# Turning the loop of a state-space stage by two chunks, so that the next sequence's first fronts stand around the norm and the output

## The chip, the core and the metric

The kernel runs on one core of a Trainium2 chip. Its engines work side by side, each strictly in its own written order, and meet through semaphores: TensorE (PE: matrix products and transposes into eight PSUM banks), VectorE (DVE), ScalarE (ACT) and GpSimd (POOL, not used in the stage of this case). The metric is the device time of one execution in microseconds. A kernel's time is the median of several runs.

## What is computed

A stack of eight blocks works on 8 sequences of 512 tokens with 128 features. The seventh is a state-space block (Mamba-2 style), and only it is touched. Cut to what matters (4 heads of 64, inner width 256, state size 128):

```
u      = layer_norm(x)
xn     = rms_norm(u) * norm_w
z, xBC, dt = split(xn @ in_proj)                 # widths 256, 512, 4
xBC    = silu(causal_conv4(xBC) + conv_b)        # x-part 256, B 128, C 128
dt     = softplus(dt + dt_bias);   dA = -exp(A_log) * dt
# scan over time: state = exp(dA) * state + dt * B xs^T ;  y = C . state
y      = (y + D * xs) * silu(z)                 # xs: the first 256 of xBC
out    = x + u + (rms_norm(y) * gnorm_w) @ out_proj
```

The scan is done by chunks: inside a chunk, y comes from a matrix of decays exp(sum of dA between two tokens) times C B^T, masked to the past; across chunks, a state is faded and added to.

## The kernel before

The function `ssd_stage` handles one sequence per pass of a loop, in four chunks of 128 tokens (`TILES` = 4). Each engine has its own program with a loop over the sequences (`Fori(0, SEQS - 1)` and a last pass written out, `more` = False). While pass s computes sequence s, it also prepares the channels of sequence s + 1. The pieces, by their names in the code:

- `outer.scale` (L311, VectorE): the rows of the input norm, `xin` for s and `xn` for s + 1. TensorE's `turn_rows` (L240) transposes `xn`, ScalarE evicts it as `xnT`.
- `channels` (L2562 TensorE, L2485 and L2487 ScalarE) and `convolve` (L2382, VectorE, three instructions): the projected channels of s + 1, one group of 128 after each chunk of s.
- `times_and_gates` (L2566, L2571): the products for dt and z. `steps_of_time` (L2365 to L2372, VectorE): dt by a series of small instructions and `da`, with ScalarE's `exp_of_time` (L2493) in its middle.
- `silu_channels` (L2500) and `silu_gates` (L2505), ScalarE; silu lies in another activation table than exp, so that each pass loads a table twice.
- `front(c)`: sums of `da` and transposes of the chunk's tokens (L2586, L2593), C B^T (L2597) and the decay triangle `seg` (L2603) on TensorE; `tok`, `decays`, `seg` on ScalarE (L2516 to L2520); `xdt`, `skip`, `xdecay`, the masked `cb` and `mix` on VectorE (L2406 to L2414). At c = 0 VectorE first writes all sixteen rows of `after_da` (L2402).
- `back(c)`: the products with the old state (L2611), for the new state (L2614) and within the chunk (L2619, "diagonal"); on VectorE the state and y (L2422 to L2436).
- `gnorm` (L203 to L228): the gated norm, with a first guess of the inverse root on ScalarE; then the transposes of `yn` (L240), their eviction `ynT` (L2530), the output product (L2637), and two additions into x (L2454, L2456).

VectorE's order in a pass is: both scales; front 0 with its sixteen rows; front 1; then for c = 0 to 3 back c, convolution c of the next sequence, with front c + 2 before the next back; the norm; `steps_of_time` for the next sequence; the two additions. TensorE turns `xn` first, then front 0, front 1, back 0, channels 0, front 2, and so on; after channels 3 the dt and z products, then the yn transposes and the output product. On ScalarE the silus of the next sequence come last in a pass.

Of the kernel before, what the change touches and what calls it, by code (L numbers as in the profile page):

```python
# [2315 lines left out]
def ssd_stage(nc, k, n_stage):  # L2316


    H, HD, INNER = 4, 64, 256
    LOG1P = log1p_series()  # L2320
    with ExitStack() as ctx:
# [24 lines left out]
                             "mix_ready", "xdt_ready", "xdecay_ready"))  # L2346
        off_done, add_done, diag_done, state_ready, y_ready, ynT_done, ynT_ready, out_done, out_taken, xin_ready = (
            sem(n) for n in ("off_done", "add_done", "diag_done", "state_ready", "y_ready", "ynT_done", "ynT_ready", "out_done", "out_taken", "xin_ready"))
        p_t, p_seg, p_cb, p_diag, p_off, p_add, p_z, p_small = k.banks

        p_xn, p_chan, p_dt, p_zs = p_z, p_z, p_cb, (p_add, p_z)
        p_yn, p_out = (p_t, p_seg), p_diag

        with nc.Block() as block:
            @block.vector
            def _(dve):
# [4 lines left out]
                def steps_of_time(s):  # L2361
                    step = Steps(dve, dt_step, s, 11)

                    dve.wait_ge(dt_done, s + 1)
                    nc.vector.tensor_tensor(raw[:, :, :], p_dt[:, 0:TILES * H].rearrange("p (t h) -> p t h", h=H),  # L2365
                                            w("ssd_dt_bias").unsqueeze(1).broadcast_to([P, TILES, H]), ALU.add).then_inc(raw_ready, 1)
                    dve.wait_ge(u_ready, s + 1)
# [20 lines left out]

                def sequence(s, more):
                    step = Steps(dve, dve_step, s, 22)  # L2390
                    outer.scale(s, lambda t: xin[:, t, :], signal=xin_ready)
                    if more:
                        outer.scale(s + 1, lambda t: xn[:, t, :], 1)
                    per_head = lambda ap, n: ap.unsqueeze(2).broadcast_to([P, H, n])

                    def front(c):
                        b = c % 2
                        if c == 0:
                            dve.wait_ge(da_ready, s + 1)
                            for at in range(TILES):  # L2400
                                for h in range(H):
                                    last = nc.vector.tensor_scalar(after_da[:, at, h, :], w("after"), da[:, at, h:h + 1], None, ALU.mult)  # L2402
                                last.then_inc(after_ready, 1)
                        dve.wait_ge(tok_ready, s * TILES + c + 1)
                        inputs = tok[:, b, 0:INNER].rearrange("p (h d) -> p h d", d=HD)
                        nc.vector.tensor_tensor(xdt[:, b, :, :], inputs, per_head(dt[:, c, :], HD), ALU.mult).then_inc(xdt_ready, 1)  # L2406
                        step(nc.vector.tensor_tensor(skip[:, b, :], tok[:, b, 0:INNER], w("ssd_d"), ALU.mult))
                        dve.wait_ge(decays_ready, s * TILES + c + 1)
                        dve.wait_ge(xdt_ready, s * TILES + c + 1)
                        nc.vector.tensor_tensor(xdecay[:, b, :, :], xdt[:, b, :, :], per_head(decays[:, b, H:2 * H], HD), ALU.mult).then_inc(xdecay_ready, 1)  # L2410
                        dve.wait_ge(cb_done, s * TILES + c + 1)
                        step(nc.vector.tensor_tensor(cb[:, b, :], p_cb[:, 0:P], w("causal"), ALU.mult))
                        dve.wait_ge(seg_ready, s * TILES + c + 1)
                        nc.vector.tensor_tensor(mix[:, b, :, :], seg[:, b, :, :], cb[:, b, :].unsqueeze(1).broadcast_to([P, H, P]), ALU.mult).then_inc(mix_ready, 1)  # L2414

# [42 lines left out]
                    step.end()  # L2458
# [5 lines left out]
                steps_of_time(0)  # L2464
                carry_wait(nc, k.spare).then_inc(out_taken, 1)
                with dve.Fori(0, SEQS - 1) as s:
                    sequence(s, True)
# [3 lines left out]
            def _(act):  # L2471
# [34 lines left out]

                def sequence(s, more):
                    nc.scalar.preload_act_table_set("natural_log_exp_and_others")
                    if more:
                        turn_rows(s + 1)  # L2510
                    for c in range(TILES):
                        b = c % 2
                        if c >= 2:
                            act.wait_ge(y_ready, s * TILES + c - 1)
                        act.wait_ge(tok_done, s * TILES + c + 1)
                        nc.scalar.copy(tok[:, b, :], p_t[:, 0:384]).then_inc(tok_ready, 1)  # L2516
                        act.wait_ge(sums_done, s * TILES + c + 1)
                        nc.scalar.activation(decays[:, b, :], p_small[:, 0:3 * H], ACT.Exp).then_inc(decays_ready, 1)
                        act.wait_ge(seg_done, s * TILES + c + 1)
                        nc.scalar.activation(seg[:, b, :, :], p_seg[:, :].rearrange("p (h i) -> p h i", i=P), ACT.Exp).then_inc(seg_ready, 1)  # L2520
                        if more and c > 0:
                            channels(s + 1, c - 1)
                    if more:
                        channels(s + 1, TILES - 1)
                    gnorm.first_guess(act, s)
                    if more:
                        exp_of_time(s + 1)
                    for n in range(2):
                        act.wait_ge(ynT_done, s * 2 + n + 1)
                        nc.scalar.activation(ynT[:, n, :], p_yn[n][:, :], ACT.Identity, scale=w("ssd_gnorm_w")[:, n:n + 1],  # L2530
                                             bias=k.const(0.0)).then_inc(ynT_ready, 1)
                    if more:
                        act.wait_ge(y_ready, (s + 1) * TILES)
                        silu_channels(s + 1)
                        silu_gates(s + 1)
# [5 lines left out]
                exp_of_time(0)  # L2541
                silu_channels(0)
                silu_gates(0)
# [5 lines left out]
            def _(pe):  # L2549
# [23 lines left out]

                def sequence(s, more):
# [3 lines left out]
                    def front(c):  # L2578
                        tokens = slice(c * P, (c + 1) * P)

                        if c == 0:
                            pe.wait_ge(da_ready, s + 1)
                        else:
                            pe.wait_ge(decays_ready, s * TILES + c)
                        for n, name in enumerate(("causal", "after", "ones")):
                            last = mm(p_small[:, n * H:(n + 1) * H], w(name), da[:, c, :], start=True, stop=True)  # L2586
                        last.then_inc(sums_done, 1)
                        if c == 0:
                            pe.wait_ge(chan_ready, (s + 1) * 4)
                        else:  # L2590
                            pe.wait_ge(tok_ready, s * TILES + c)
                        for m in range(3):
                            last = nc.tensor.transpose(p_t[:, m * P:(m + 1) * P], chan[:, m, tokens], w("ident"))  # L2593
                        last.then_inc(tok_done, 1)
                        if c > 0:
                            pe.wait_ge(mix_ready, s * TILES + c)
                        mm(p_cb[:, 0:P], chan[:, 2, tokens], chan[:, 3, tokens], start=True, stop=True).then_inc(cb_done, 1)  # L2597

                        pe.wait_ge(after_ready, s * TILES + c + 1)
                        if c > 0:  # L2600
                            pe.wait_ge(seg_ready, s * TILES + c)
                        for h in range(H):
                            last = mm(p_seg[:, h * P:(h + 1) * P], after_da[:, c, h, :], w("causal"), start=True, stop=True)  # L2603
                        last.then_inc(seg_done, 1)

                    def back(c):
# [8 lines left out]
                        if c == 0:  # L2615
                            pe.wait_ge(out_taken, s + 1)
# [196 lines left out]
```

## Time and profile before

| | us |
|---|---|
| median of 3 runs (3317.68 to 3323.32) | 3319.0 |
| the profiled execution, its own time | 3331.58 |
| its span, first to last instruction | 3329.8 |
| state-space stage within the span (2216.38 to 2638.37) | 422 |
| VectorE busy in that stage | 313 |
| TensorE / ScalarE busy in that stage | 289 / 151 |

An engine's row in a timeline has its start, its duration, the engine, the line, what it writes and reads, and in square brackets how long the engine stood idle before it and what released it. A timeline merges neighbouring instructions of one line; "x4" then says how many there are, and the duration runs from the first start to the last end. Each TensorE product of this stage is two instructions.

### The profile page before, as it was taken

The numbers are of one execution on the slowest core, as the hardware profiler recorded it, in microseconds if no ns is written. First come the engines' busy times: TensorE is split into PE (matmuls) and PEld (weight loads), VectorE is DVE, ScalarE is ACT, GpSimd is POOL, SyncE is SP. The second block draws the span as 40 slices with busy tenths as digits, with TensorE's granted clock in tenths as the row PEclk, the third lists the DMA queues.
The fourth block names the chain that finished last, engine by engine and source line by source line (L and its number), as shares of the span: only waits on it lengthen the run. The fifth ranks groups of instructions, "written<-read, shape, count | busy, mean of one in ns | idle before, by whom it ended". The sixth has DMA issues, their size and how long they took to land. (4 is left out here: it accounts for less than half of the span.)

```text
span 3329.8 us, 58195 instructions
## 1 busy us (share of the span) xinstructions
PE 2630.9 (79%) x19328; PEld 1547.1 (46%) x19328; DVE 2241.5 (67%) x6890; ACT 1535.9 (46%) x2717; POOL 733.0 (22%) x1116
## 2 busy tenths in 40 slices
PE   5885878777688999995888869957767568887896
PEld 2332555555453444442333347836656423333685
DVE  4345756666776676667888846657777678885664
ACT  2432543332345555551566646633333236665563
POOL 0002000000000000002566446230000046664633
PEclk9897889999799999997789869977677669987898
DMA  4002000000000000001333103310000033330333
GB/s 183 0 0 73 0 0 1 0 0 0 0 0 1 0 0 0 0 0 43 73 78 78 40 22 100 83 46 0 0 0 0 10 76 69 78 78 4 94 91 88
DMA packets 114980, 117.41 MB, mean 35 GB/s; under 512 B 15408, under 2 KB 103984, under 8 KB 112688
## 3 DMA queue, kind: packets, MB, share of 16 engines
q1 hardware_dynamic: 104880, 96.78, 11.2%
q0 software_dynamic: 8192, 16.79, 1.8%
q8 instruction: 97, 1.59, 0.2%
q10 hardware_dynamic: 1728, 1.57, 0.2%
q14 instruction: 83, 0.68, 0.1%
HBM read 60.82 MB, written 53.74 MB: 34 GB/s over the span
## 5 line engine op out<-in xcount | busy, mean ns | idle before, releaser
L1360 DVE CUSTOM_DVE_ANT_0 bank<-bank,late 128x512 f32<-128x512 f32 (+3 forms) x1024 | 471.9, 521 | 111.1 <-PE bank L1719 108.6
L1563 ACT ACTIVATE attn_weights<-bank 128x512 f32<-128x512 f32 (+1 forms) x768 | 363.1, 524 | 184.1 <-PE bank L1760 180.7
L1451 POOL TENSOR_SCALAR attn_xr<-x,attn_outer_mean_var,attn_outer_rstd 128x128 f32<-128x128 f32 x64 | 50.6, 793 | 1529.6 <-DVE attn_outer_rstd L295 1529.6
L1484 POOL TENSOR_SCALAR_AFFINE_SELECT attn_weights<-attn_weights 128x256 f32<-128x256 f32 x512 | 202.0, 407 | 303.1 <-ACT attn_weights L1563 299.4
L1760 PE MATMUL bank<-attn_stack 50*128 50x512 bf16 (+3 forms) x1024 | 187.3, 331 | 72.2 <-ACT attn_weights L1563 42.6
L1128 ACT ACTIVATE taylor_weights<-bank,consts 128x1024 f32<-128x1024 f32 (+1 forms) x192 | 176.1, 968 | 111.8 <-PE bank L1188 111.8
L1785 PE MATMUL bank<-attn_weights,attn_vals 128*32 128x512 f32 (+3 forms) x2048 | 214.3, 519 | 3.1 <-DVE attn_turned L1352 3.1
L1065 DVE SCALAR_TENSOR_TENSOR taylor_weights<-taylor_weights,early 128x1024 f32<-128x1024 f32 (+1 forms) x192 | 191.7, 1039 | 6.3 <-ACT taylor_weights L1128 2.5
L1078 DVE RECIPROCAL taylor_den<-taylor_den 128x512 f32<-128x512 f32 x32 | 107.3, 3353 | 124.5 <-ACT taylor_den L1134 124.5
L2097 DVE TENSOR_TENSOR moe_prod<-bank,moe_gate 128x384 f32<-128x384 f32 x184 | 102.5, 557 | 129.1 <-ACT moe_gate L2200 124.0
L1719 PE MATMUL bank<-attn_stack 48*128 48x512 bf16 (+3 forms) x1024 | 151.8, 333 | 27.1 <-DVE attn_biggest L1360 20.0
L2162 POOL DMA_INDIRECT moe_picked<-slot_rows_out,moe_slot x128 | 122.3, 955 | 175.1 <-DMA slot_rows_out<-moe_result 135.3
L2290 PE MATMUL bank<-late,moe_prodT 128*128 x1104 | 156.4, 278 | 2.6 <-ACT moe_prodT L2204 2.6
L1196 PE MATMUL bank<-taylor_weights,taylor_vals 128*32 128x512 f32 (+3 forms) x2048 | 151.1, 436 | 0.0
L2290 PEld LDWEIGHTS bank<-late,moe_prodT 128*128 128x128 f32 x1104 | 139.8, 194 | 8.3 <-issue 4.1
L1360 DVE DVE_READ_ACCUMULATOR2_ANT attn_biggest<- 128x1 f32 x1024 | 143.4, 140 | 0.0
L2153 POOL DMA_INDIRECT slot_rows_in<-moe_hr,moe_slot x128 | 123.9, 968 | 60.8 <-issue 43.6
L2204 ACT COPY moe_prodT<-bank 128x384 f32<-128x384 f32 x184 | 88.0, 478 | 104.1 <-PE bank L2299 103.0
L1760 PEld LDWEIGHTS bank<-attn_stack 50*128 50x128 bf16 x1024 | 59.8, 101 | 147.5 <-ACT attn_weights L1563 96.5
L2266 PE MATMUL bank<-expert_parts,moe_parts 128*128 x368 | 122.8, 334 | 1.5 <-ACT moe_parts L2194 1.2
L2267 PE MATMUL bank<-expert_parts,moe_parts 128*128 x368 | 121.9, 331 | 0.0
L2268 PE MATMUL bank<-expert_parts,moe_parts 128*128 x368 | 121.5, 330 | 0.0
(447 smaller groups left out, 5956.2 us busy)
## 6 DMA issues: line engine op xcount, KB each, us to landing
moe_xin<-slot_rows_in SPq DMA_DIRECT2D x184, 64.0 KB
slot_rows_out<-moe_result SPq DMA_DIRECT2D x184, 64.0 KB
attn_scratch<-attn_parts SPq DMA_DIRECT2D x60, 192.0 KB
attn_stack<-attn_scratch SPq DMA_DIRECT2D x28, 384.0 KB
attn_stack<-attn_scratch SPq DMA_DIRECT2D x36, 288.0 KB
attn_scratch<-attn_parts SPq DMA_DIRECT2D x60, 128.0 KB
attn_stack<-attn_max_rows SPq DMA_DIRECT2D x256, 2.0 KB
slot_rows_in<-zero SPq DMA_DIRECT2D x2, 1984.0 KB, 14.9
```

What stands on the lines that cost most here:

```text
L1065: nc.vector.scalar_tensor_tensor(part(n, side, b), part(n, side, b), 0.5, causal(b), ALU.add, ALU.mult).then_inc(weight_ready, 1)
L1128: nc.scalar.activation(part(n, side, b), k.psum[:, 2 * side:2 * side + 2, 0:USED[b]], ACT.Square, bias=k.const(4.0 / 32.0 ** 0.5), scale=C ...
L1196: last = mm(bank[32 * g:32 * g + 32, j * P:512], stationary(j, n * GROUP + g), weights[:, n % 2, g, FLAT[b] + c:FLAT[b] + c + 512 - j * P] ...
L1360: last = nc.vector.tensor_tensor_reduce(rows[:, e, c:c + n], rows[:, e, c:c + n], w("attn_future")[:, 512 - n:512], -1.0, 3e38, ALU.add, A ...
L1484: last = nc.gpsimd.affine_select(own, own, [[0, 2], [1, P]], ALU.is_ge, 0.0, base=0, channel_multiplier=-1)
L1563: nc.scalar.activation(weights[:, p % SLOTS, e, FLAT[u]:FLAT[u] + USED[u]], p_score[:, e, 0:USED[u]], ACT.Exp, scale=SCALE).then_inc(weigh ...
L1719: last = mm(rows[:, e, c:c + (i + 1) * P], stack[own, b, 0, p, i * P:(i + 1) * P], stack[own, b, 1, p, 0:(i + 1) * P], start=True, stop=True)
L1760: last = mm(p_score[:, e, c:c + 512 - j * P], stack[own, b, 1, p, j * P:(j + 1) * P], stack[own, b, 0, p, j * P:512], start=True, stop=True)
L1785: last = mm(p_sum[32 * c:32 * c + 32, j * P:512], vals[:, j * HEADS + h, (1 - e_of_rows) * VW:(3 - e_of_rows) * VW], weights[:, (2 * m + c ...
L2153: nc.gpsimd.indirect_dma_start(out=rows_in[part][:, :], out_offset=at, in_=hr[:, row, :], in_offset=None).then_inc(sent[part], 16)
L2266: mm(bank[:, 0:HIDDEN], parts[:, i % 4, 0, :], k.expert_parts[:, 0, bass.ds(at, HIDDEN)], start=True, stop=False)
L2290: ins = mm(p_down[:, 0:P], prodT[:, i % 2, m * P:(m + 1) * P], w("moe_wd")[:, bass.ds(owners[i] + m * P, P)], start=(m == 0), stop=(m == H ...
```

## The change

Fronts 0 and 1 of the next sequence move to the end of the pass. VectorE's order at the end of a pass becomes: back 3; the raw times (split off `steps_of_time`); convolution 3; the rest of `steps_of_time`; four rows of `after_da` for chunk 0 (with a signal of their own); front 0; the other twelve rows; the gated norm; front 1; the two additions. A pass then begins with both scales and back 0. ScalarE does the exponential, the silus, the table load and chunk 0 before the norm's first guess, and chunk 1 after the `ynT` evictions. TensorE does front 0 after the gate products and front 1 between the yn transposes and the output product. Ahead of the loop, `prepare(0)` and `front(0, 1)` are done once. The PSUM banks are dealt out anew: the output product and the first gate product have a bank of their own, the sums share the token bank, and the two state products share one. VectorE goes on doing all the rows and triangles itself. The core of the diff, with what is only moved cut out:

```diff
-        p_t, p_seg, p_cb, p_diag, p_off, p_add, p_z, p_small = k.banks
-
-        p_xn, p_chan, p_dt, p_zs = p_z, p_z, p_cb, (p_add, p_z)
-        p_yn, p_out = (p_t, p_seg), p_diag
+        p_t, p_seg, p_cb, p_diag, p_states, p_gate, p_z, p_out = k.banks
+        p_small, p_off, p_add = p_t[:, 3 * P:4 * P], p_states[:, 0:INNER], p_states[:, INNER:2 * INNER]
+        p_xn, p_chan, p_dt, p_zs, p_yn = p_z, p_z, p_cb, (p_gate, p_z), (p_gate, p_z)
...
# VectorE
+                def decay_rows(s, c, signal):
+                    for h in range(H):
+                        last = nc.vector.tensor_scalar(after_da[:, c, h, :], w("after"), da[:, c, h:h + 1], None, ALU.mult)
+                    last.then_inc(signal, 1)
...
+                def prepare(s, step):
+                    steps_of_time(s)
+                    dve.wait_ge(da_ready, s + 1)
+                    decay_rows(s, 0, first_after_ready)
+                    front(s, 0, step)
+                    for c in range(1, TILES):
+                        decay_rows(s, c, after_ready)
...
-                    front(0)
                     for c in range(TILES):
-                        if c + 1 < TILES:
-                            front(c + 1)
+                        if 0 < c < TILES - 1:
+                            front(s, c + 1, step)
                         back(c)
                         if more:
+                            if c == TILES - 1:
+                                raw_times(s + 1)
                             convolve(s + 1, c)
+                    if more:
+                        prepare(s + 1, step)
                     gnorm.stats(dve, s, lambda t: y[:, t, :])
                     gnorm.scale(dve, s, lambda t: yn[:, t, :], lambda t: y[:, t, :])
                     if more:
-                        steps_of_time(s + 1)
+                        front(s + 1, 1, step)
                     xs = k.x[:, bass.ds(s * TILES, TILES), :]
...
# ScalarE
+                def prepare(s):
+                    exp_of_time(s)
+                    silu_channels(s)
+                    silu_gates(s)
+                    nc.scalar.preload_act_table_set("natural_log_exp_and_others")
+                    chunk(s, 0)
...
                     if more:
                         channels(s + 1, TILES - 1)
+                        act.wait_ge(y_ready, (s + 1) * TILES)
+                        prepare(s + 1)
                     gnorm.first_guess(act, s)
-                    if more:
-                        exp_of_time(s + 1)
                     for n in range(2):
                         act.wait_ge(ynT_done, s * 2 + n + 1)
...
                     if more:
-                        act.wait_ge(y_ready, (s + 1) * TILES)
-                        silu_channels(s + 1)
-                        silu_gates(s + 1)
+                        chunk(s + 1, 1)
...
# TensorE, sequence()
-                        if c == 0:
-                            pe.wait_ge(out_taken, s + 1)
                         pe.wait_ge(mix_ready, s * TILES + c + 1)
...
-                    front(0)
                     for c in range(TILES):
-                        if c + 1 < TILES:
-                            front(c + 1)
+                        if 0 < c < TILES - 1:
+                            front(s, c + 1)
                         back(c)
                         if more:
                             channels(s + 1, c)
                     if more:
                         times_and_gates(s + 1)
+                        front(s + 1, 0)
+                        pe.wait_ge(zs_ready, (s + 2) * 2)
                     pe.wait_ge(gnorm.rows_ready, s + 1)
                     for n in range(2):
                         transpose_tiles(nc, pe, p_yn[n], lambda t: yn[:, t, n * P:(n + 1) * P], w("ident")).then_inc(ynT_done, 1)
+                    if more:
+                        front(s + 1, 1)
                     pe.wait_ge(ynT_ready, (s + 1) * 2)
+                    pe.wait_ge(out_taken, s + 1)
                     for t in range(TILES):
```

## Rows read from the trace of the kernel before

**Rows 1.** Busy time by stretch, the whole stage: bounds, length, PE, PEld, DVE, ACT, POOL busy (instructions), clock, DMA.

```profile
2216.38:2638.37 421.99, 288.88 (x1376) 240.99 (x1376) 313.13 (x970) 151.19 (x290) 0.00 (x0) 0.70 0.00 0
```

**Rows 2.** Timeline of VectorE: loop starts, and the turn from 2349.09.

```profile
2249.97 1.16 DVE L311 TENSOR_SCALAR ssd_xin<-x,ssd_outer_mean_var,ssd_outer_rstd 128x128 f32 x4 [0.15 <-issue]
...
2349.09 1.16 DVE L311 TENSOR_SCALAR ssd_xin<-x,ssd_outer_mean_var,ssd_outer_rstd 128x128 f32 x4 [0.53 <-issue]
...
2351.24 3.22 DVE L2402 TENSOR_SCALAR ssd_after_da<-resident,ssd_da 128x128 f32<-128x128 f32 x16
...
2354.86 0.43 DVE L2406 TENSOR_TENSOR ssd_xdt<-ssd_tok,ssd_dt 128x256 f32<-128x256 f32 x1 [0.40 <-ACT ssd_tok L2516]
...
2357.18 0.69 DVE L2414 TENSOR_TENSOR ssd_mix<-ssd_seg,ssd_cb 128x512 f32<-128x512 f32 x1 [0.90 <-ACT ssd_seg L2520]
...
2362.94 2.33 DVE L2382 SCALAR_TENSOR_TENSOR ssd_conv<-ssd_padded,late,ssd_conv 128x512 f32<-128x512 f32 x3 [0.99 <-ACT ssd_conv L2487]
...
2380.50 0.42 DVE L2436 TENSOR_TENSOR ssd_y<-ssd_skip,ssd_zs 128x256 f32<-128x256 f32 x1
...
2382.89 2.33 DVE L2382 SCALAR_TENSOR_TENSOR ssd_conv<-ssd_padded,late,ssd_conv 128x512 f32<-128x512 f32 x3 [1.96 <-ACT ssd_conv L2487]
...
2388.79 1.14 DVE L228 TENSOR_SCALAR ssd_yn<-ssd_y,ssd_gnorm_rstd 128x256 f32<-128x256 f32 x4
...
2390.75 1.85 DVE L2370 SCALAR_TENSOR_TENSOR ssd_dt<-ssd_dt,ssd_u 128x16 f32<-128x16 f32 x9
...
2396.26 0.69 DVE L2456 TENSOR_TENSOR x<-x,bank 128x512 f32 x1 [2.63 <-PE bank L2637]
...
2397.65 1.16 DVE L311 TENSOR_SCALAR ssd_xin<-x,ssd_outer_mean_var,ssd_outer_rstd 128x128 f32 x4 [0.52 <-issue]
...
2597.66 1.11 DVE L311 TENSOR_SCALAR ssd_xin<-x,ssd_outer_mean_var,ssd_outer_rstd 128x128 f32<-128x128 f32 x4
...
2609.47 0.42 DVE L2436 TENSOR_TENSOR ssd_y<-ssd_skip,ssd_zs 128x256 f32<-128x256 f32 x1
```

**Rows 3.** Timeline of ScalarE in the same turn.

```profile
2354.35 0.48 ACT L2516 COPY ssd_tok<-bank 128x384 f32<-128x384 f32 x1 [1.03 <-PE bank L2593]
...
2390.69 1.63 ACT L2530 ACTIVATE ssd_ynT<-bank,consts,late 128x512 f32<-128x512 f32 x2 [0.17 <-PE bank L240]
...
2392.34 1.28 ACT L2500 ACT_TABLE_LOAD   x1
...
2393.63 2.19 ACT L2500 ACTIVATE ssd_chan<-ssd_conv 128x512 f32<-128x512 f32 x4
...
2395.73 1.06 ACT L2505 ACTIVATE ssd_zs<-bank 128x512 f32<-128x512 f32 x2
```

**Rows 4.** Timeline of TensorE: the products that the moved work waits for.

```profile
2340.96 1.97 PE L240 MATMUL bank<-resident,ssd_yn 128*128 128x128 f32 x8 [3.30 <-DVE ssd_yn L228]
...
2351.38 1.12 PE L240 MATMUL bank<-resident,ssd_xn 128*128 128x128 f32 x4 [3.80 <-DVE ssd_xn L311]
...
2354.53 1.92 PE L2603 MATMUL bank<-resident,ssd_after_da 128*128 128x128 f32 x8
...
2359.58 1.00 PE L2619 MATMUL bank<-ssd_xdt,ssd_mix 128*128 128x64 f32 x8
...
2379.53 2.02 PE L2562 MATMUL bank<-ssd_xnT,late 128*128 128x512 f32 x2
...
2381.34 1.71 PE L2566 MATMUL bank<-late,ssd_xnT 128*128 128x4 f32 x8
...
2392.37 3.78 PE L2637 MATMUL bank<-late,ssd_ynT 128*128 128x128 f32 x16 [0.87 <-ACT ssd_ynT L2530]
...
2607.16 1.81 PE L2619 MATMUL bank<-ssd_xdt,ssd_mix 128*128 128x64 f32 x8
```

**Rows 5.** Busy time by stretch: two stretches with the granted clock, columns as in rows 1.

```profile
2355.00:2357.00 2.00, 2.00 (x14) 2.00 (x14) 1.24 (x4) 0.52 (x1) 0.00 (x0) 0.66 0.00 0
2377.00:2379.00 2.00, 2.00 (x8) 1.82 (x8) 1.93 (x3) 0.00 (x0) 0.00 (x0) 0.50 0.00 0
```

More of the change, by code:

```diff
@@ L2319, in ssd_stage @@
     H, HD, INNER = 4, 64, 256
+    FRONT_STEPS = 4
     LOG1P = log1p_series()
@@ L2393, in sequence @@
                         outer.scale(s + 1, lambda t: xn[:, t, :], 1)
-                    per_head = lambda ap, n: ap.unsqueeze(2).broadcast_to([P, H, n])
-                    def front(c):
-                        b = c % 2
-                        if c == 0:
[L2399 to L2414, printed above, removed]
                     def back(c):
@@ L2463, in _ @@
                     convolve(0, m)
-                steps_of_time(0)
                 carry_wait(nc, k.spare).then_inc(out_taken, 1)
+                raw_times(0)
+                step = Steps(dve, dve_step, 0, FRONT_STEPS)
+                prepare(0, step)
+                front(0, 1, step)
+                step.end()
                 with dve.Fori(0, SEQS - 1) as s:
@@ L2505, in silu_gates, with chunk @@
                         nc.scalar.activation(zs[:, 2 * n:2 * n + 2, :], p_zs[n][:, :].rearrange("p (t d) -> p t d", d=INNER), ACT.Silu).then_inc(zs_ready, 1)
+                def chunk(s, c):
+                    b = c % 2
+                    if c >= 2:
+                        act.wait_ge(y_ready, s * TILES + c - 1)
+                    act.wait_ge(tok_done, s * TILES + c + 1)
+                    nc.scalar.copy(tok[:, b, :], p_t[:, 0:384]).then_inc(tok_ready, 1)
+                    act.wait_ge(sums_done, s * TILES + c + 1)
+                    nc.scalar.activation(decays[:, b, :], p_small[:, 0:3 * H], ACT.Exp).then_inc(decays_ready, 1)
+                    act.wait_ge(seg_done, s * TILES + c + 1)
+                    nc.scalar.activation(seg[:, b, :, :], p_seg[:, :].rearrange("p (h i) -> p h i", i=P), ACT.Exp).then_inc(seg_ready, 1)
+                def prepare(s):
[4 more added lines that the diff above has]
+                    chunk(s, 0)
                 def sequence(s, more):
-                    nc.scalar.preload_act_table_set("natural_log_exp_and_others")
                     if more:
                         turn_rows(s + 1)
[L2511 to L2521, printed above, removed]
+                    for c in range(1, TILES):
+                        if c > 1:
+                            chunk(s, c)
+                        if more:
                             channels(s + 1, c - 1)
@@ L2540, in _ @@
                     channels(0, m)
-                exp_of_time(0)
-                silu_channels(0)
-                silu_gates(0)
+                prepare(0)
+                chunk(0, 1)
                 with act.Fori(0, SEQS - 1) as s:
@@ L2572, in times_and_gates, with front @@
                         last.then_inc(z_done, 1)
+                def front(s, c):
+                    tokens = slice(c * P, (c + 1) * P)
+                    if c == 0:
+                        pe.wait_ge(da_ready, s + 1)
+                    else:
+                        pe.wait_ge(decays_ready, s * TILES + c)
+                    for n, name in enumerate(("causal", "after", "ones")):
+                        last = mm(p_small[:, n * H:(n + 1) * H], w(name), da[:, c, :], start=True, stop=True)
+                    last.then_inc(sums_done, 1)
+                    if c == 0:
+                        pe.wait_ge(chan_ready, (s + 1) * 4)
+                    else:
+                        pe.wait_ge(tok_ready, s * TILES + c)
+                    for m in range(3):
+                        last = nc.tensor.transpose(p_t[:, m * P:(m + 1) * P], chan[:, m, tokens], w("ident"))
+                    last.then_inc(tok_done, 1)
+                    if c > 0:
+                        pe.wait_ge(mix_ready, s * TILES + c)
+                    mm(p_cb[:, 0:P], chan[:, 2, tokens], chan[:, 3, tokens], start=True, stop=True).then_inc(cb_done, 1)
+                    if c == 0:
+                        pe.wait_ge(first_after_ready, s + 1)
+                    else:
+                        pe.wait_ge(after_ready, s * (TILES - 1) + c)
+                    if c > 0:
+                        pe.wait_ge(seg_ready, s * TILES + c)
+                    for h in range(H):
+                        last = mm(p_seg[:, h * P:(h + 1) * P], after_da[:, c, h, :], w("causal"), start=True, stop=True)
+                    last.then_inc(seg_done, 1)
                 def sequence(s, more):
@@ L2577, in sequence @@
                         turn_rows(s + 1)
[L2578 to L2604, printed above, removed]
                     def back(c):
@@ L2644, in _ @@
                 times_and_gates(0)
+                front(0, 0)
+                front(0, 1)
                 with pe.Fori(0, SEQS - 1) as s:
```

24 lines of the change are left out of this document (20 added, 4 removed).

## The prediction

> **What bounds the kernel now.** The view of stretches comes first: the state-space stage takes 422 us of the span and VectorE is busy 313 us of them, more than TensorE (289) and ScalarE (151) [rows 1]. The change touches no other stage and no DMA, so everything is decided here. VectorE's timeline comes next, since it works strictly in its written order and every other engine in the stage waits for it in turn. Its loop begins with the input norm at 2249.97 and again, seven passes later, at 2597.66: 49.67 us a pass [rows 2]. In one pass the reader is to see where it stands idle (in brackets): 0.53 at the loop's end, 0.40 for the turned tokens, 0.90 for the decay triangle, 0.99 and 1.96 for convolutions, 2.63 for the output product [rows 2]. Last come ScalarE's and TensorE's timelines for what feeds these waits, and the granted clock [rows 3 to 5].
>
> I cut a pass into four stretches: from the first convolution (2362.94) to the end of the last y, E (2380.92), 17.98 us; E to the end of the gated norm's rows, T (2389.93), 9.0; T to the next loop start, L (2397.65), 7.7; and loop start (2349.09) to first convolution (2362.94), 13.85 [rows 2]. The first stays: chunks 2 and 3, their backs and the convolutions keep their order. The other three make 49.67 - 17.98 = 31.7 in the mean pass, and the change rebuilds them. It removes no VectorE instruction, so it can win only by waiting less.
>
> **E to T after the change.** Before the norm VectorE now does, in this order: raw times, convolution 3, the series for dt, four decay rows, the whole front of chunk 0, twelve decay rows.
> - Raw times need the dt products, which end at 2381.34 + 1.71 = E + 2.1 [rows 4]; the wait for convolution 3 (until E + 2.0 before [rows 2]) merely moves in front of them. Raw costs about 0.2 (nine small instructions take 1.85 [rows 2]), the convolution 2.33: E + 4.7.
> - The series is twelve small instructions, 12 x 1.85/9 = 2.5: da is ready at E + 7.2. Its former 0.5 us wait for ScalarE's exponential is hidden by convolution 3; that is the one wait truly gained here. Four of sixteen decay rows are 3.22/4 = 0.8 [rows 2]: E + 8.0.
> - The front needs the token copy. ScalarE must first do the exponential (two small ones, about 0.5), a table load 1.28, four channel silus 2.19, two gates 1.06 and the load back, 1.28 [rows 3]: from raw at E + 2.3 to E + 8.6. TensorE's transposes feed the copy too: it began 1.85 after the turned rows were through (2351.38 + 1.12 to 2354.35) at the low clock [rows 3, 4], so E + 7.2 + 1.9 = E + 9.1. Copy plus hand-over are 0.5: VectorE starts at E + 9.1 to 9.6 and has stood still 1.1 to 1.6. Until now this ScalarE chain ran beside the output product, where VectorE was waiting anyway.
> - The front itself, first instruction to end of mix, took 2354.86 to 2357.87, 3.0 with its 0.90 wait for the triangle [rows 2], 2.1 without: E + 11.4 to 12.6. Twelve decay rows, 2.4; the norm, from the end of the convolution (2385.22) to T, 4.7 [rows 2]. T is E + 18.5 to 19.7; I take 19.1, since the clock is granted at either level there.
>
> A rule of the Trainium skill speaks against this order. The row shows a table load of 1.28 with the first silu 0.01 behind it and 0.02 ahead of it the end of the ynT copies [rows 3]. ScalarE: Activation LUTs, section "What ACT_TABLE_LOAD costs", adds a drain of about 1380 ns to each switch; with both switches now in front of the token copy, the sum by it, an estimate, would grow by some 18 us in all.
>
> **T to L.** VectorE now does front(1), x plus xin, x plus the output.
> - TensorE starts after more than 7 us without work, so at the low clock: 1.97 for the yn transposes [rows 4], then front(1), whose token copy begins 1.85 later, T + 3.9. VectorE's xdt starts at T + 4.4, a new wait of over 4 us where the dt series used to stand. The mix ends 3.0 later, T + 7.4; x plus xin (0.7, as the other x addition [rows 2]): T + 8.1.
> - The output product now queues behind front(1) on TensorE. The triangle ends 2356.45 - 2352.50 = 3.95 after the transposes [rows 4], at T + 6.0; the product takes 3.78 at the low clock, about 1.9 at the high: T + 7.9 to 9.8. From the x addition to L it is 1.39 (2396.26 to 2397.65 [rows 2]). L is T + 9.5 to 11.3. I take 9.9: matmuls run without a gap from T on, so the clock should rise before the product ends.
>
> **L to the first convolution.** The two norm passes end when TensorE turns the rows, at L + 2.3 (2351.38 against 2349.09 [rows 2, 4]). Then TensorE does in its order the turn 1.12, the state product (half the columns of the channel product, 1.0), the diagonal 1.81, the channel product 2.02, and eviction and hand-over take 1.34 (2381.55 to 2382.89) [rows 2, 4]. VectorE's chunk-0 back waits for the first two products and its convolution for the rest: formerly sixteen decay rows and two fronts covered all this, now nothing does. At the low clock the sum is L + 9.6, about 0.2 less for overlap, 9.4; at the high one (diagonal 1.00 [rows 4], the others halved) 6.8. I take 8.0.
>
> **The other edits.** Costed at nothing: the shared banks (sums in the token bank, both state products in one) add no wait, since TensorE already waited for the decays and for y before writing there; yn's transposes wait for the gates, done over 9 us earlier; the output bank of its own takes the wait for the last output off the diagonal, but at the loop's start that addition is already over. Chunk 0's separate signal spares its triangle the twelve other decay rows, 2.4, counted above. If a bank wait did bite, it would cost once per chunk what delays it, some tenths.
>
> **The sum.** 19.1 + 9.9 + 8.0 = 37.0 against 31.7: +5.3 in each of six full passes, +32. Before the loop the fronts and decay rows leave the first pass: tokens 3.8 after da (ScalarE's 6.3 against the series' 3.0, and the copy), then 2.2, 2.4 and 2.1, L at da + 10.7, first convolution 6.8 to 9.4 later; formerly 0.4 + 13.85 after da. That is +3.3 to +5.9, I take 4.6. The last hand-over has no next convolution: E to T +10.1, T to L +2.2, and y of chunk 0 comes 1.16 + 1.3 = 2.5 after L instead of 12.2 (2597.66 to 2609.89 [rows 2]): +2.6. Together +39. Low bounds (18.5 + 9.5 + 6.8 = 34.8): 6 x 3.1 + 3.3 + 1.6 = +24. High (19.7 + 11.3 + 9.4 = 40.4): 6 x 8.7 + 5.9 + 4.6 = +63. The profiled execution took 3331.6 (span 3329.8 and 1.8 around it), 12.6 above the median of the runs; it would take 3371. The same addition to the median 3319 gives 3358.
>
> **Rivals.**
> - *The tail runs at the high clock.* With front(1) between transposes and product, TensorE's work after T is one burst. If 2.4 GHz were granted from T on, the token copy would come as soon as ScalarE has finished ynT (0.6 + 1.63 [rows 3]), front at T + 2.8, L at T + 7.0. Then 18.5 + 7.0 + 6.8 = 32.3 and about +6 in all: 3325. For it: the clock rose to 0.66 and on within 5 us of work from 2351.38 [rows 4, 5]. Against it: from 2377 to 2379 TensorE was busy throughout and had 0.50 [rows 5], and ahead of T it will have had nothing to do for over 7 us. The Trainium skill (TensorE: Matmul & The Clock Gate, "Why this matters for your kernels") asks for matmul bursts without long idle gaps; the new gap before T is the reverse. Chance 9 in 100.
> - *Faster: the high clock in the whole hand-over.* If it also holds around E, the dt products end before E and the raw times wait no more: E to T 16.5, 30.3 in all, 1.4 less than before; with the first and last pass -8: 3311. It decides once the three stretches fall below 31.7, which needs both TensorE gaps to leave the clock up; the channel product of 2.02 just before E [rows 4] is the low clock. 6 in 100.
> - *Slower still:* above +63, if ScalarE's switches cost more in front of the tokens than their rows, or low-clock products also delay the back of chunk 1: around 3385. 7 in 100.
> - *My forecast:* 78 in 100, between 3343 and 3382.
>
> **The numbers.** 0.2%, 6.6 us, is about what can be told from no change. Faster: the second rival, 0.06. Within 0.2%: most of the first, 0.07. Slower: 0.87. The range goes from 3334, part way to the first rival, to 3383, and leaves out about 2 in 10.
>
> **What would show it.** In the profile after: a pass of about 55 us; E to T near 19 with the token copy of chunk 0 as releaser ahead of xdt; after T a wait of 4 us for the token copy of chunk 1; waits on the state product and the diagonal in chunk 0's back, and of 2 us at convolution 0; VectorE's busy time in the stage still near 313. I am wrong if the stretch from E to T is under 17, or if xdt of chunk 1 starts within 3 us of T.

## The result, and the profile after

The changed kernel takes 3365.8 us in the median of 4 runs (3363.8 to 3372.5), the kernel before 3318.3 (3316.4 to 3323.3) beside it: ratio 1.0142 [1.0127, 1.0157], 47 us slower. The prediction was 3358, range 3334 to 3383, slower.

The first view is the stretch of the stage in the changed kernel (columns as in [rows 1]).

```profile
2206.65:2671.88 465.23, 302.21 (x1376) 254.03 (x1376) 314.22 (x970) 151.69 (x291) 0.00 (x0) 0.66 0.00 0
```

Against [rows 1] the stage is 43.2 us longer with the same 970 VectorE instructions and 1.1 us more of VectorE's busy time. The rest must be standing still, and the waits of VectorE over the stage show which. Each line names what waits, what it waits for, the sum in us, how often, and the longest. Before the change:

```profile
DVE x L2456 <- PE bank L2637: 26.4, 8, 6.2
DVE ssd_conv L2382 <- ACT ssd_conv L2487: 23.0, 17, 2.0
DVE ssd_mix L2414 <- ACT ssd_seg L2520: 13.7, 15, 1.8
DVE ssd_xdt L2406 <- ACT ssd_tok L2516: 8.2, 14, 0.9
...
DVE ssd_dt L2368 <- ACT ssd_u L2494: 4.2, 8, 0.5
DVE ssd_skip L2434 <- PE bank L2619: 3.9, 6, 0.7
```

And after it:

```profile
DVE ssd_xdt L2402 <- ACT ssd_tok L2528: 45.6, 17, 4.5
DVE ssd_conv L2384 <- ACT ssd_conv L2503: 20.3, 12, 2.2
DVE ssd_raw L2364 <- PE bank L2589: 13.9, 7, 2.2
DVE ssd_state L2432 <- PE bank L2640: 13.6, 7, 2.1
DVE x L2469 <- PE bank L2665: 10.9, 8, 6.2
DVE ssd_mix L2410 <- ACT ssd_seg L2532: 9.6, 12, 0.9
DVE ssd_skip L2444 <- PE bank L2643: 7.8, 7, 1.2
...
DVE ssd_dt L2370 <- ACT ssd_u L2510: 0.5, 1, 0.5
```

The wait for the output product shrinks by 15.5, those for the convolutions, the triangle and the exponential by 10.5 together. Tokens cost 37.4 more, the raw times 13.9, the state product 13.6 and the diagonal 3.9. That is +42.8 of the stage's +43.2.

VectorE's timeline, from the end of the last y of one pass to the first convolution of the next, shows where in a pass they lie (in brackets the idle time and its releaser):

```profile
2388.53 0.42 DVE L2446 TENSOR_TENSOR ssd_y<-ssd_skip,ssd_zs 128x256 f32<-128x256 f32 x1
2391.12 0.17 DVE L2364 TENSOR_TENSOR ssd_raw<-bank,late 128x16 f32<-128x16 f32 x1 [2.16 <-PE bank L2589]
...
2395.97 0.88 DVE L2393 TENSOR_SCALAR ssd_after_da<-resident,ssd_da 128x128 f32<-128x128 f32 x4
2398.14 0.42 DVE L2402 TENSOR_TENSOR ssd_xdt<-ssd_tok,ssd_dt 128x256 f32<-128x256 f32 x1 [1.29 <-ACT ssd_tok L2528]
...
2406.22 1.14 DVE L228 TENSOR_SCALAR ssd_yn<-ssd_y,ssd_gnorm_rstd 128x256 f32<-128x256 f32 x4
2411.80 0.43 DVE L2402 TENSOR_TENSOR ssd_xdt<-ssd_tok,ssd_dt 128x256 f32<-128x256 f32 x1 [4.45 <-ACT ssd_tok L2528]
...
2415.99 0.69 DVE L2469 TENSOR_TENSOR x<-x,bank 128x512 f32 x1 [0.57 <-PE bank L2665]
...
2417.38 1.16 DVE L311 TENSOR_SCALAR ssd_xin<-x,ssd_outer_mean_var,ssd_outer_rstd 128x128 f32 x4 [0.52 <-issue]
...
2421.67 0.42 DVE L2432 COPY ssd_state<-bank 128x256 f32<-128x256 f32 x1 [2.06 <-PE bank L2640]
2423.27 0.42 DVE L2444 TENSOR_TENSOR ssd_skip<-bank,ssd_skip 128x256 f32<-128x256 f32 x1 [1.18 <-PE bank L2643]
...
2426.49 1.54 DVE L2384 SCALAR_TENSOR_TENSOR ssd_conv<-ssd_padded,late,ssd_conv 128x512 f32<-128x512 f32 x2 [2.24 <-ACT ssd_conv L2503]
```

Cut at the prediction's marks (E 2388.95, T 2407.36, L 2417.38), this pass has 18.41 from E to T, 10.02 from T to L, then 9.11 to the next first convolution. Cut so, the seven passes between loop starts give these means, beside seven of before:

| mean us | before | predicted | after |
|---|---|---|---|
| loop start to first convolution | 15.1 | 8.0 | 8.9 |
| first convolution to E | 18.0 | 18.0 | 18.1 |
| E to T | 8.7 | 19.1 | 18.9 |
| T to L | 7.9 | 9.9 | 10.1 |
| pass | 49.7 | 55.0 | 56.0 |

ScalarE's timeline shows the chain ahead of chunk 0's tokens, TensorE's the row turn one pass earlier and then the products around the norm and the loop start:

```profile
2391.87 1.28 ACT L2516 ACT_TABLE_LOAD   x1
2393.16 2.19 ACT L2516 ACTIVATE ssd_chan<-ssd_conv 128x512 f32<-128x512 f32 x4
2395.26 1.06 ACT L2521 ACTIVATE ssd_zs<-bank 128x512 f32<-128x512 f32 x2
2396.33 1.28 ACT L2538 ACT_TABLE_LOAD   x1
2397.63 0.48 ACT L2528 COPY ssd_tok<-bank 128x384 f32<-128x384 f32 x1
```

```profile
2365.47 0.66 PE L240 MATMUL bank<-resident,ssd_xn 128*128 128x128 f32 x4 [3.80 <-DVE ssd_xn L311]
...
2407.50 1.94 PE L240 MATMUL bank<-resident,ssd_yn 128*128 128x128 f32 x8 [8.70 <-DVE ssd_yn L228]
...
2413.18 2.70 PE L2665 MATMUL bank<-late,ssd_ynT 128*128 128x128 f32 x16
2419.67 1.11 PE L240 MATMUL bank<-resident,ssd_xn 128*128 128x128 f32 x4 [3.79 <-DVE ssd_xn L311]
2420.57 1.06 PE L2640 MATMUL bank<-ssd_xdecay,ssd_tok 128*128 128x256 f32 x2
2421.43 1.81 PE L2643 MATMUL bank<-ssd_xdt,ssd_mix 128*128 128x64 f32 x8
2423.03 2.02 PE L2585 MATMUL bank<-ssd_xnT,late 128*128 128x512 f32 x2
```

The clock of three stretches completes it (seventh number after the bounds: 1.00 is 2.4 GHz, 0.50 is 1.2): granted in full as chunk 0's front begins, at half within the 8.7 us in which TensorE has nothing to do, and still at half while it works without a gap behind them. In this pass the clock had fallen already ahead of the gap, while the products of the triangle ran (0.84 from 2397 to 2398, 0.50 from 2398 to 2399), and so it had in three others; in the remaining three it fell inside the gap.

```profile
2395.00:2397.00 2.00, 1.01 (x9) 1.01 (x10) 1.67 (x9) 1.98 (x4) 0.00 (x0) 1.00 0.00 0
2401.00:2403.00 2.00, 0.00 (x0) 0.00 (x0) 2.00 (x11) 0.00 (x0) 0.00 (x0) 0.50 0.00 0
2409.00:2411.00 2.00, 2.00 (x12) 2.00 (x11) 0.00 (x0) 1.18 (x2) 0.00 (x0) 0.50 0.00 0
```

### The profile page after: what moved, and what is told of

Same layout as the page of the kernel before. It is cut to its first block and busy times, and to the rows that moved or that the text cites. A ratio compares the mean times of both kernels' runs of the same rounds, so it can differ in the third digit from the quotient of the medians.

```text
span 3364.3 us, 58202 instructions
## 1 busy us (share of the span) xinstructions
PE 2638.0 (78%) x19328; PEld 1558.9 (46%) x19328; DVE 2242.6 (67%) x6890; ACT 1536.4 (46%) x2717; POOL 733.2 (22%) x1116
```

## The experiments

The theory: the moved work formerly covered VectorE's waits, and these now stand bare ("cover"). One rival is that the shared banks cost; another, inside the theory, is that the clock behind the 8.7 us gap does most of it, and not the order as such. Each ratio is to the kernel before in the same series of runs.

**banks_only.** The kernel before, in its old order, with the new banks; only the yn transposes stay in the token and sum banks.

```diff
-        p_t, p_seg, p_cb, p_diag, p_off, p_add, p_z, p_small = k.banks
+        p_t, p_seg, p_cb, p_diag, p_states, p_gate, p_z, p_out = k.banks
+        p_small, p_off, p_add = p_t[:, 3 * P:4 * P], p_states[:, 0:INNER], p_states[:, INNER:2 * INNER]
...
-                        if c == 0:
-                            pe.wait_ge(out_taken, s + 1)
...
                     pe.wait_ge(ynT_ready, (s + 1) * 2)
+                    pe.wait_ge(out_taken, s + 1)
```

> The kernel before with the change's bank layout alone (sums in the token bank, both state products in one bank, an own bank for the output and for the first gate product; the yn transposes stay in the token and triangle banks, because the order before needs the gate banks then). Theory Cover (the time is lost because work that used to stand inside VectorE's waits was moved out of them): no change, 3315 to 3323 us, a pass of 49.7 us. Rival Banks (the shared banks make someone wait): most of the loss is here, 3340 to 3366 us, with new waits on the sums or the state products.

3313.5 us, ratio 0.9988 [0.9972, 1.0004], passes of 47.8 to 50.8, 49.7 in the mean as before. In the old order the new banks cost nothing that can be told. What this run does not test is the new order with these banks, and the new banks of the yn transposes; filled_and_busy below leaves little room for either.

**rows_behind_norm.** The changed kernel, with the twelve late decay rows behind the norm instead of ahead of it, into the wait for chunk 1's tokens.

```diff
+                def late_rows(s):
                     for c in range(1, TILES):
                         decay_rows(s, c, after_ready)
...
                     gnorm.scale(dve, s, lambda t: yn[:, t, :], lambda t: y[:, t, :])
                     if more:
+                        late_rows(s + 1)
                         front(s + 1, 1, step)
```

> The changed kernel with the twelve decay rows of chunks 1 to 3 moved from ahead of the norm to behind it, where VectorE waits 4.45 us for the tokens of chunk 1. Theory Cover: E to T falls by 2.4 us, the wait for the tokens falls to about 2.0, T to L stays near 10.2; 2.4 us in each of seven passes, 17 in all: 3349 us. Rival Clock (the long gap on TensorE ahead of the norm and the low clock behind it are the loss): the products behind T keep their length, no change worth telling, 3360 to 3366 us. Rival Banks: 3366 us.

3353.2 us, ratio 1.0102 [1.0071, 1.0133]. By the ratios 13 us of the 47 are back, where 17 were expected. From E to T it is 17.0 in the mean, 1.9 less, T to L stays at 9.95, and the token wait behind the norm falls from 4.45 to 2.10 in every pass. Put into that wait, 2.4 us of rows cost nothing there; ahead of the norm a little less than their length was won, since chunk 0's tokens are now waited for 1.9 us in most passes, where it was 1.3.

**wait_filled.** More of the same: behind the norm, ahead of front 1, come x plus xin, the twelve rows and the next sequence's `xin` scale (which leaves the loop's start).

```diff
-                    outer.scale(s, lambda t: xin[:, t, :], signal=xin_ready)
...
-                    if more:
-                        front(s + 1, 1, step)
                     xs = k.x[:, bass.ds(s * TILES, TILES), :]
                     dve.wait_ge(xin_ready, s + 1)
                     step(nc.vector.tensor_tensor(xs, xs, xin[:, :, :], ALU.add))
+                    if more:
+                        late_rows(s + 1)
+                        outer.scale(s + 1, lambda t: xin[:, t, :], signal=xin_ready)
+                        front(s + 1, 1, step)
```

> The changed kernel with the twelve decay rows, the addition of xin and the next sequence's xin scale all put behind the norm and ahead of the front of chunk 1. Theory Cover: the wait for the tokens of chunk 1 nearly disappears (0 to 0.5 us), E to T falls by 2.4 us and the stretch from L to the first convolution by the 1.15 us of the scale; 3.6 us in each of seven passes, 25 in all: 3341 us. Rival Clock and rival Banks: 3360 to 3366 us.

3330.8 us, ratio 1.0042 [1.0024, 1.006]: 33 us of the 47 are back, more than the 25 that were expected from the order alone. VectorE's timeline shows the token wait down to 0.34. TensorE's shows two row turns, each behind a gap of 2.6 us instead of 3.8 since only one scale is ahead of them, one at the high clock and one at the low; the two convolution rows of VectorE's are those behind them.

```profile
2354.13 0.43 DVE L2402 TENSOR_TENSOR ssd_xdt<-ssd_tok,ssd_dt 128x256 f32<-128x256 f32 x1 [0.34 <-ACT ssd_tok L2533]
...
2364.63 1.54 DVE L2384 SCALAR_TENSOR_TENSOR ssd_conv<-ssd_padded,late,ssd_conv 128x512 f32<-128x512 f32 x2 [1.35 <-ACT ssd_conv L2508]
...
2417.98 2.33 DVE L2384 SCALAR_TENSOR_TENSOR ssd_conv<-ssd_padded,late,ssd_conv 128x512 f32<-128x512 f32 x3 [2.23 <-ACT ssd_conv L2508]
```

```profile
2360.33 0.66 PE L240 MATMUL bank<-resident,ssd_xn 128*128 128x128 f32 x4 [2.63 <-DVE ssd_xn L311]
...
2411.15 1.11 PE L240 MATMUL bank<-resident,ssd_xn 128*128 128x128 f32 x4 [2.62 <-DVE ssd_xn L311]
```

From turn to convolution it is 4.3 us in the one (2360.33 to 2364.63) and 6.8 in the other. Three of seven passes were of the first kind; in the changed kernel one was. So the clock has a share of its own in what this edit gave: two more passes that are shorter by some 2.5 us.

**pe_kept_busy.** To price the clock alone: the changed kernel with five more channel products, whose results nobody reads, on TensorE ahead of the yn transposes.

```diff
                         front(s + 1, 0)
+                        for n in range(5):
+                            mm(p_diag[:, :], w("ssd_wx")[:, 0:P], xnT[:, :], start=True, stop=True)
                         pe.wait_ge(zs_ready, (s + 2) * 2)
```

> The changed kernel with five extra channel products (512 columns each, read by nobody) on TensorE between the front of chunk 0 and the yn transposes, in a gap of 8.7 us. They add work and no wait for VectorE, and should leave the clock at 2.4 GHz behind the norm. Rival Clock: all of the loss comes back, 3319 us. Theory Cover: only what the low clock lengthens comes back, T to L 10.2 to 7.5 and up to 2 us between L and the first convolution, so 3333 to 3350 us; the token wait behind the norm is still 2 to 3 us and the waits of chunk 0's back remain. If the extra products run past T, the kernel is slower than 3366 us and the run tells nothing.

3364.5 us, ratio 1.0141 [1.0109, 1.0174]: no change, and no answer either. TensorE's timeline shows that the products ended 3.2 us before the transposes could begin (3.2 to 4.4 in the seven passes). The two stretches show that here the clock was still granted in full through this gap and fell after the transposes had begun.

```profile
2406.16 1.50 PE L240 MATMUL bank<-resident,ssd_yn 128*128 128x128 f32 x8 [3.21 <-DVE ssd_yn L228]
```

```profile
2403.00:2406.00 3.00, 0.00 (x0) 0.00 (x0) 2.19 (x12) 0.50 (x2) 0.00 (x0) 1.00 0.00 0
2407.00:2409.00 2.00, 2.00 (x12) 2.00 (x11) 0.00 (x0) 1.40 (x2) 0.00 (x0) 0.50 0.00 0
```

**pe_kept_busy7.** The same with seven products.

```diff
+                        for n in range(7):
+                            mm(p_diag[:, :], w("ssd_wx")[:, 0:P], xnT[:, :], start=True, stop=True)
```

> The changed kernel with seven extra channel products (read by nobody) between the front of chunk 0 and the yn transposes; five had ended 3.2 us ahead of the transposes and the clock had fallen to 0.50 again by the time of the second group of transposes. With seven about 1 us of gap is left. Rival Clock (the low clock behind the norm is the loss): 3319 us. Theory Cover (waits are bare because the work that filled them is elsewhere): the part that the low clock lengthens comes back, T to L 10.2 to 7.5 us and L to the first convolution 8.9 to 7 in most passes, 3333 to 3350 us; the wait for the tokens of chunk 1 is still 2 us or more. Over 3366 us if the products run past T.

3340.9 us, ratio 1.0067 [1.005, 1.0084]. The gap is 1.76 in the pass shown (1.1 to 2.6 in all seven), the transposes take 1.06 instead of 1.94, and the clock stays up behind them:

```profile
2406.89 1.06 PE L240 MATMUL bank<-resident,ssd_yn 128*128 128x128 f32 x8 [1.76 <-DVE ssd_yn L228]
```

```profile
2407.00:2409.00 2.00, 2.00 (x20) 2.00 (x20) 0.00 (x0) 1.45 (x3) 0.00 (x0) 1.00 0.00 0
```

T to L is 6.4 to 6.9 in five of the seven passes (8.2 in the other two): the 7.0 of the prediction's first rival, reached by work that the change does not have. E to T is near that of the changed kernel (19.3 in the mean against 18.9), and chunk 1's tokens are still waited for, 2.7 to 3.2 us. Through the clock alone come 25 us of the 47 by the medians; by the passes, 53.3 in the mean against 56.0, it is 19. It works through waits that stand bare: in wait_filled the clock behind T is as low as in the changed kernel (transposes of 1.94), and the tokens of chunk 1 are waited for only 0.35.

**filled_and_busy.** Both remedies: wait_filled with the five products of pe_kept_busy.

```diff
+                        late_rows(s + 1)
+                        outer.scale(s + 1, lambda t: xin[:, t, :], signal=xin_ready)
+                        front(s + 1, 1, step)
...
+                        for n in range(5):
+                            mm(p_diag[:, :], w("ssd_wx")[:, 0:P], xnT[:, :], start=True, stop=True)
```

> The changed kernel with the two remedies together: rows, xin addition and xin scale behind the norm (as in the run with the filled wait), and extra channel products (read by nobody) ahead of the yn transposes, five here because the gap is 2.4 us shorter. Theory now (bare waits, and a low clock that lengthens what they wait for; nothing else): the two account for the whole loss, 3310 to 3330 us, with E to T near 16.9, no wait for the tokens of chunk 1 and the output added within 8 us of T. Rival (a third cost is left, in the turned order itself or in the banks): 3335 us or more. Rival (both remedies act on the same microseconds): near the filled wait alone, 3328 to 3334 us.

3322.0 us, ratio 1.0008 [0.9998, 1.0018]: all but some 3 us are back. Alone the two gave 33 (filled) and 25 (busy), together 44, so they overlap: the clock stretches the very waits that the filling covers. Chunk 1's front starts 4.0 us after T with no wait, the output addition 6.1 after T (in the pass with T at 2400.40; in one of the six passes that can be cut so the clock fell behind T, and T to L took 9.8 instead of 7.5). Not all of the 44 us is loss undone. The filling also takes the `xin` scale from the loop's start, where it stood in the kernel before as well; behind a row turn at the low clock this made the stretch from L to the first convolution 8.0 instead of 9.1, so by an estimate some 8 us in seven passes. Of the change's own loss as much may be left.

**dt_before_norm.** From the other side: the kernel before, of which only the dt series (with its raw times and exponential) is moved ahead of the norm.

```diff
+                            if c == TILES - 1:
+                                raw_times(s + 1)
                             convolve(s + 1, c)
-                    gnorm.stats(dve, s, lambda t: y[:, t, :])
-                    gnorm.scale(dve, s, lambda t: yn[:, t, :], lambda t: y[:, t, :])
                     if more:
                         steps_of_time(s + 1)
+                    gnorm.stats(dve, s, lambda t: y[:, t, :])
+                    gnorm.scale(dve, s, lambda t: yn[:, t, :], lambda t: y[:, t, :])
```

> The kernel before with one part of the change alone: raw times ahead of convolution 3, the rest of the dt series behind it and ahead of the norm, ScalarE's exponential accordingly. The banks, the fronts and the decay rows stay. Theory Cover: E to T grows by 2.5 to 2.9 us, the wait for the output product grows by the same and T to L stays at 7.7 to 8.2, since the products set it; 2.5 to 2.9 us in each of seven passes: 3335 to 3339 us. Rivals Banks and Clock: the same instructions in the same banks with the same products, 3315 to 3322 us.

3344.5 us, ratio 1.0081 [1.0064, 1.0098]: 25 us by the medians, more than expected. E to T grows by 2.4 to 2.7 and T to L stays: the series has left the output product's shadow, and there VectorE waits instead. Its waits for the output product between 2300 and 2590, first in the kernel before, then here:

```profile
DVE x L2456 <- PE bank L2637: 14.7, 5, 3.1
```

```profile
DVE x L2459 <- PE bank L2641: 30.2, 5, 6.2
```

That is 3.1 us more a pass, as long as the series took there with the wait in it (2389.85 to 2393.02). The mean pass is 52.7, 3.0 more than before, 21 in seven passes: 2.7 of the 3.0 lie from E to T, 0.1 from T to L, and 0.3 at the loop's start, with 15 to 16 us to the first convolution in most passes, where before three of seven had under 14. This one move, without a front, is a loss of half the size of the whole change.

**out_wait_filled.** The same idea used for a gain: in the kernel before, what waits for nothing goes into the wait for the output product: eight of the decay rows and the next `xin` scale.

```diff
                     step(nc.vector.tensor_tensor(xs, xs, xin[:, :, :], ALU.add))
+                    if more:
+                        decay_rows(s + 1, 0, 2)
+                        outer.scale(s + 1, lambda t: xin[:, t, :], signal=xin_ready)
                     dve.wait_ge(out_done, s + 1)
```

> The kernel before with its wait for the output product filled the other way round: eight decay rows of the next sequence (chunks 0 and 1) and its xin scale stand between the two additions into x; a pass then begins with the xn scale and eight decay rows. Theory Cover: the wait falls from 2.6 to 3.1 us to under 0.5, T to L stays, and the rows are turned 1.16 us earlier, so that 1.2 to 2.8 us go in each of seven passes: 3298 to 3310 us. If VectorE's waits are not what a pass is made of: 3317 us.

3306.3 us, ratio 0.9958 [0.9942, 0.9975], passes of 47.3 to 49.3. The waits for the output product between 2300 and 2590 fall from 14.7 to 0.5, while those for the tokens rise from 6.1 to 10.7.

**out_wait_front0.** The same, and TensorE and ScalarE do front 0 ahead of turning the next rows, so that TensorE isn't idle while the scales run.

```diff
# TensorE, likewise ScalarE
-                    if more:
-                        pe.wait_ge(zs_ready, (s + 1) * 2)
-                        turn_rows(s + 1)
...
                     front(0)
+                    if more:
+                        pe.wait_ge(zs_ready, (s + 1) * 2)
+                        turn_rows(s + 1)
```

> The kernel of the run with the filled output wait, and TensorE and ScalarE do the front of chunk 0 ahead of turning the next sequence's rows. Theory Cover: the token copy of chunk 0 is ready when VectorE ends the xn scale, and the waits of the first two fronts are shorter; another 1 to 2 us in each pass, 3288 to 3302 us. The rival here: the turned rows come later and the first convolution waits for them, which takes the gain back: 3305 us or more.

3288.6 us, ratio 0.9911 [0.9894, 0.9927], passes of 44.2 to 46.2: the fastest version here, faster than both kernels. VectorE's timeline at the end of a pass, and TensorE's at the turn:

```profile
2463.02 1.66 DVE L2393 TENSOR_SCALAR ssd_after_da<-resident,ssd_da 128x128 f32<-128x128 f32 x8
2464.59 1.11 DVE L311 TENSOR_SCALAR ssd_xin<-x,ssd_outer_mean_var,ssd_outer_rstd 128x128 f32 x4
2465.96 0.69 DVE L2461 TENSOR_TENSOR x<-x,bank 128x512 f32 x1 [0.25 <-PE bank L2644]
...
2469.98 0.42 DVE L2408 TENSOR_TENSOR ssd_xdt<-ssd_tok,ssd_dt 128x256 f32<-128x256 f32 x1
```

```profile
2469.66 1.06 PE L240 MATMUL bank<-resident,ssd_xn 128*128 128x128 f32 x4
...
2474.66 1.08 PE L2569 MATMUL bank<-ssd_xnT,late 128*128 128x512 f32 x2
```

2.8 us of work now stand where VectorE waited 2.63 [rows 2], the tokens are there when it asks, and TensorE comes to the turn without a gap: by the channel product, 1.08 against 2.02 after the change, the clock is high. How much of this step is the order's and how much the clock's was not separated.

## Why the prediction was right, point by point

- **E to T: as worked out.** The raw times started at E + 2.2 (2.1 predicted), the first decay rows at E + 7.0 (7.2), xdt at E + 9.2 after a wait of 1.29 (9.1 to 9.6, after 1.1 to 1.6), T came at E + 18.4 in the pass shown and 18.9 in the mean (19.1). Over the seven passes it was 18.4 to 19.8, a little wider than the stated 18.5 to 19.7; the lower end was added up wrongly, since E + 9.1 and 2.1 make 11.2 and not 11.4. rows_behind_norm and dt_before_norm moved one piece each and the stretch followed.
- **The table loads.** The sum by the rows held: the silus begin 0.01 after the load, and the second load 0.01 after the gates. The drain of about 1380 ns that the Trainium skill adds to each switch (ScalarE: Activation LUTs, "What ACT_TABLE_LOAD costs") does not show in this trace, in which the switch costs its 1.28 us.
- **T to L: as worked out.** The token wait after T was 4.45 (over 4 predicted), xdt at T + 4.4 (4.4), the output's addition at T + 8.6 (7.9 to 9.8), L at T + 10.1 in the mean (9.9). The product's 2.70, between the 3.78 of the low clock and its half, says that the clock rose within it, as assumed (granted 0.50 from 2413 to 2414, 1.00 from 2415 to 2416). The low clock at T came in all seven passes (transposes of 1.94), but the reason given for it, the gap, is only part of the story: in four of the seven the clock had fallen before the gap began.
- **L to the first convolution: right in kind, mis-sized.** The waits on the state product (2.06), the diagonal (1.18) and convolution 0 (2.24) came where they were named. I took 8.0, between 6.8 at the high clock and 9.4 at the low; it was 8.9, because six of seven passes ran at 9.0 to 9.1, with the products at 1.06, 1.81 and 2.02, and one at 7.8. This term alone is 0.9 of the 1.0 us by which the mean pass missed.
- **First and last pass: small misses.** From the stage's start to the first convolution it was +5.3 (4.6 predicted), behind the first convolution of the last hand-over +0.5 (2.6); between the two, over six passes, +37.5 (32).
- **The sum.** +43 in the stage by the two profiled executions, +47 by the medians, against +39. The stages that the change does not touch were 8.7 us shorter in the profiled execution of after (its span is 34.5 longer, its stage 43.2), so a few us of this difference can't be settled.
- **The rivals.** The high clock after T did not come by itself. Its price was too low: pe_kept_busy7 made the clock high after T and got T to L at 7.2 in the mean (7.0), but measured 3340.9 and not 3325: E to T was 19.3, where the rival had 18.5, and L to the first convolution stayed at 8.7, where it had 6.8. The faster rival needed two gaps to leave the clock up; neither did. The banks added nothing in the old order, and ScalarE's switches cost their rows and no more.
- **What the prediction under-rated.** It used the clock as a level at which to price rows. pe_kept_busy7 shows it as a part of the loss that can be taken away by itself, 25 us by the medians; wait_filled takes back 33 while the clock behind T is still low.

What was not tried: turning the loop by one chunk, with front 1 left in its old place.

## What to carry to other kernels

In a loop of engines that each work in order, work that waits for nothing is cover: before moving it, find the wait that it hides where it stands, and price that wait bare. To judge by these runs, turning a loop like this one pays only if what is moved lands in a wait of at least its length; here most of it was put ahead of the norm, where VectorE waited little, and the waits that it had hidden opened behind the norm and at the loop's start. The small edit, eight decay rows and a scale into the largest wait that the list of waits names, with TensorE's order mended so that it doesn't stand idle ahead of the turn, gave 0.9% where the large turn lost 1.4%.

## What was not expected of the hardware

The same idle time of TensorE ends at either clock. After 3.80 us the row turn at 2365.47 of the changed kernel took 0.66 us and after 3.79 us the one at 2419.67 took 1.11; with 2.62 and 2.63 us in wait_filled both levels came too. In pe_kept_busy7 the clock was granted in full to the end of a gap of 4.11 us (the row turn at 2415.91 took 0.66 us).

Nor does the clock fall only where TensorE is idle. Ahead of the yn transposes of pe_kept_busy it was granted in full through 3.21 us without work and fell once they ran; after 1.76 us, in pe_kept_busy7, it stayed up. Work without a gap does not hold it either: behind the turn at 2365.47 of the changed kernel TensorE was busy throughout, and the clock fell from 0.98 (2366 to 2367) to half.

```profile
2367.00:2368.00 1.00, 1.00 (x5) 0.93 (x5) 0.30 (x2) 0.00 (x0) 0.00 (x0) 0.50 0.00 0
```
